# Two layers of cross-attention and mixture-of-experts on one core: values in the gram products, transposed context, slot tables for the first and last batches

**Profile.** One profiled execution on the slowest core, in us unless ns is written; L12 is line 12 of the kernel. 1 busy time (PEld: TensorE's weight loads), 2 busy tenths in 40 slices (PEclk: granted clock), 3 DMA queues, 4 the chain that ended last, 5 costly groups with the idle time before them and its releaser, 6 DMA issues.

```text
span 1186.7 us, 30593 instructions
## 1 busy us (share of the span) xinstructions
PE 1121.3 (94%) x11200; PEld 1004.1 (85%) x11200; DVE 825.6 (70%) x2368; ACT 727.2 (61%) x2193; POOL 289.8 (24%) x394
## 2 busy tenths in 40 slices
PE   4999999999999999999999999999999999999664
PEld 2998989889898988989898898989889898989443
DVE  2555577777777777777777777777777777767564
ACT  3656485674848567484856748485674848565423
POOL 2101231321313132131313213131321313130321
PEclk9999999999999999999999999999999999999776
DMA  3000000000000000000000000000000000000000
GB/s 146 8 4 9 1 12 1 14 1 12 1 2 9 0 12 0 11 1 2 9 0 12 0 11 1 2 9 0 12 0 11 1 4 3 0 9 1 6 3 3
DMA packets 14154, 10.14 MB, mean 9 GB/s; under 512 B 3616, under 2 KB 13856, under 8 KB 13984
## 3 DMA queue, kind: packets, MB, share of 16 engines
q1 hardware_dynamic: 14112, 9.57, 2.6%
HBM read 8.52 MB, written 1.05 MB: 8 GB/s over the span
## 4 chain that ended last, share of the span: by engine, by line
PE 76%; DVE 11%; ACT 5%; issue 5%; POOL 2%; DMA 0%; DVEq 0%; POOLq 0%; ACTq 0%; SPq 0%
PE core_bank L411 22%; PE core_bank L409 18%; PE layer_bank L421 6%; PE pre_bank L490 4%; ACT A L734 3%; PE layer_bank L663 2%; PE layer_bank L674 2%; DVE F L856 2%; PE layer_bank L574 2%; PE layer_bank L646 2%; PE layer_bank L580 2%; PE pre_bank L459 2%; PE pre_bank L421 1%; DVE moe L1114 1%; PE layer_bank L562 1%
## 5 line engine op out<-in xcount | busy, mean ns | idle before, releaser
L411 PEld LDWEIGHTS core_bank<-F,EE 128*128 128x128 f32 x2560 | 319.1, 191 | 52.4 <-DVE F L856 28.3
L411 PE MATMUL core_bank<-F,EE 128*128 128x128 f32 x2560 | 359.3, 279 | 3.6 <-DVE F L856 1.8
L409 PE MATMUL core_bank<-E_work 128*128 128x128 f32 x2048 | 279.7, 279 | 7.2 <-DVE F L856 7.0
L409 PEld LDWEIGHTS core_bank<-E_work 128*128 128x128 f32 x2048 | 250.2, 192 | 26.9 <-issue 18.9
L724 ACT ACTIVATE EE<-core_bank 128x512 f32<-128x512 f32 x320 | 187.5, 606 | 69.3 <-PE core_bank L409 67.8
L856 DVE SCALAR_TENSOR_TENSOR F<-E_work,core_bank 128x512 f32<-128x512 f32 x256 | 169.5, 678 | 22.6 <-ACT EE L724 22.3
L728 ACT ACTIVATE E_work<-core_bank 128x512 f32<-128x512 f32 x256 | 152.5, 605 | 42.7 <-PE core_bank L411 40.8
L1160 POOL TENSOR_TENSOR A<-A,rinv 128x512 f32<-128x512 f32 x64 | 66.5, 1040 | 210.7 <-DVE rinv L888 210.7
L734 ACT ACTIVATE P<-S,negmax 128x128 f32<-128x128 f32 x256 | 99.0, 390 | 15.0 <-DVE negmax L1082 15.0
L1140 POOL TENSOR_TENSOR rstd_q<-mv_q,const_eps 128x1 f32<-128x1 f32 x16 | 3.0, 189 | 334.6 <-DVE mv_q L864 334.6
L409 PE MATMUL core_bank<-E_first 128*128 128x128 f32 x512 | 72.0, 281 | 0.5
(11 more groups left out here) (206 smaller groups left out, 2132.6 us busy)
## 6 DMA issues: line engine op xcount, KB each, us to landing
packed<-weights_dram SPq DMA_DIRECT2D x1, 3577.0 KB, 13.5
x_pre<-x_dram SPq DMA_DIRECT2D x16, 64.0 KB, 1.7
ctx_pre<-ctx_dram SPq DMA_DIRECT2D x16, 64.0 KB, 1.7
x_post<-x_dram SPq DMA_DIRECT2D x16, 64.0 KB, 1.9
ctx_post<-ctx_dram SPq DMA_DIRECT2D x16, 64.0 KB, 1.8
out_dram<-x SPq DMA_DIRECT2D x16, 64.0 KB, 1.5
packed<-weights_dram SPq DMA_DIRECT2D x1, 387.0 KB, 3.5
mask_post<-mask_dram SPq DMA_DIRECT2D x16, 16.0 KB, 1.7
```

Of the source, the lines that this page charges most:

```text
L409: last = mm(out, src[:, hd, :], src[:, hd, :], start=True, stop=True)
L411: last = mm(out, EE[:, hd, :], F[:, hd, :], start=True, stop=True)
```

**Timings so far.**

| what | value |
|---|---|
| median of 3 runs | 1190.33 us (1188.81 to 1190.39) |
| the profiled execution, its own time | 1188.48 us |
| its span, first to last instruction | 1186.7 us |
| granted TensorE clock, mean | 0.979 of full |
| busy: PE / PEld / DVE / ACT / POOL | 1121.3 / 1004.1 / 825.6 / 727.2 / 289.8 us |
| HBM read, written | 8.52 MB, 1.05 MB |

**Task.**

```python
# layer 0, per batch b and head h; xn = layernorm(x)
q, k, v = xn @ Wq + bq, ctx @ Wk + bk, ctx @ Wv + bv      # heads of width 8
A = softmax(q_h @ k_h.T)                                  # 128 x 128
scale = 1 / max(sum(A, axis=-2))
V = scale * A.T
for _ in range(6):
    KV = A @ V
    V = 0.25 * V @ (13 I - KV @ (15 I - KV @ (7 I - KV)))
X = A @ V @ (A @ v_h)
x1 = x + concat(X) @ Wo + bo
x2 = x1 + moe0(layernorm(x1))        # 16 experts, grouped top 4, swiglu, and a shared one
# layer 1
q, k, v = layernorm(x2) @ Wq.T + bq, ctx @ Wk.T + bk, ctx @ Wv.T + bv
x3 = x2 + concat(softmax(where(mask, q_h @ k_h.T / sqrt(8), -1e9)) @ v_h) @ Wo.T + bo
out = x3 + moe1(layernorm(x3))       # 8 experts, top 2, squared relu, and a shared one
```

**Change tried.** The products A v leave their own step: the values stand as 8 more columns behind each head's transposed A, so that each gram product has 136 columns and gives A A^T and A v together, three heads to a bank, in six parts instead of four; the transposed A v that `finish` needs is now turned in the next core pass. The heads of a batch are taken in another order in E. The context is given to the kernel already transposed, and its two transposes go. The first pass (`before` of batch 0) and the last one (core 15, `finish` of 14 and 15, `second` of 13, 14 and 15 in one pass of 240 half slots) have tables of their own, and other banks; the tables of the steady passes are new too. The exponential's table is loaded at the start, x of batch 0 is loaded ahead of the weights, and the normalisation uses another DVE instruction, in which the reciprocal root is a broadcast operand.

```diff
+GRAM = 3
+GRAMS = -(-HEADS // GRAM)
...
+LAST = 240
...
+        A, A_T = sb("A", HEADS, P), sb("A_T", HEADS, P + DH)
...
+        def head_at(k):
+
+            return GROUP * (k % GROUPS) + k // GROUPS
+
+        def gram_part(t):
+
+            return range(GRAM * t, min(GRAM * (t + 1), HEADS))
+
+        def gram_bank(t, first):
+            return [*spare, *pre_bank][t] if first else pre_bank[t % 2]
+
+        def grams_for(g):
+
+            return -(-(GROUP * (g + 1)) // GRAM)
...
-        def pipeline(engine, core, before, finish, second):
-
-            def body(c, has_core=True, has_before=True, has_finish=True, has_second=True, wide=False):
+        def pipeline(engine, at, at_head, at_last, core, before, finish, second):
+
+            def head(c):
+                for h in range(LAST):
+                    before(c + 1, h, at_head["before"], True)
+
+            def body(c, has_finish=True, has_second=True):
                 for h in range(HALVES):
-                    if has_core:
-                        core(c, h)
+                    core(c, h, at)
                     if has_second:
-                        second(c - 2, h, wide, has_before)
+                        second(c - 2, h, at, False)
                     if has_finish:
-                        finish(c - 1, h, wide)
-                    if has_before:
-                        before(c + 1, h, wide)
-
-            body(-1, has_core=False, has_finish=False, has_second=False, wide=True)
+                        finish(c - 1, h, at, False)
+                    before(c + 1, h, at, False)
+
+            def last(c):
+                for h in range(LAST):
+                    if h < HALVES:
+                        core(c, h, at)
+                    second(c - 2, h, at_last["second0"], True)
+                    second(c - 1, h, at_last["second1"], True)
+                    second(c, h, at_last["second2"], True)
+                    finish(c - 1, h, at_last["finish0"], False)
+                    finish(c, h, at_last["finish1"], True)
+
+            head(-1)
             body(0, has_finish=False, has_second=False)
             body(1, has_second=False)
             body(2)
             with engine.Fori(3, B - 1) as c:
                 body(c)
-            body(B - 1, has_before=False)
-            body(B, has_core=False, has_before=False, wide=True)
-            body(B + 1, has_core=False, has_before=False, has_finish=False, wide=True)
-
-
-
+            last(B - 1)
 
         spare = [*core_bank, bank[2]]
         scores0_bank = [bank[1], bank[2], *pre_bank]
...
+        def up1_bank(i, last):
+            return [*pre_bank, bank[2]][i] if last else bank[2 - i % 2]
+
+        def down1_bank(i, last):
+            return [bank[1], *pre_bank][i] if last else bank[1 + i % 2]
+
+        def finish_bank(i, last):
+            return core_bank[i] if last and i < 2 else bank[0]
...
         PE_AT = {
-            "before.x_ctx_T": (12,), "before.qkv": (17,), "before.scores": (25,), "before.A_T": (45, 55, 59, 62,),
-            "before.A_v": (64,), "before.colsum_T": (68,), "before.Av_turned": (70,), "before.scale": (70,),
-            "before.gram": (72, 74, 76, 79,), "finish.u_E": (1, 8, 14, 18,), "finish.u_turned": (4, 10, 17,),
-            "finish.out": (21,), "finish.xn_T": (29,), "finish.logits": (33,), "finish.up_gate": (42, 52,),
-            "finish.up_linear": (45, 60,), "finish.up_shared": (63,), "finish.hidden_T": (70, 73, 75,),
-            "finish.down": (79,), "second.x_ctx_T": (4,), "second.qkv": (6,), "second.scores": (9,),
-            "second.P_T": (41, 45, 48, 50,), "second.P_v": (53,), "second.out": (55,), "second.xn_T": (63,),
-            "second.logits": (64,), "second.up": (65, 68, 72,), "second.down": (75, 77, 78,),
+            "core.Av_turned": (5,), "before.x_T": (15,), "before.qkv": (18,), "before.scores": (23,),
+            "before.A_T": (43, 48, 51, 52,), "before.colsum_T": (65,), "before.scale": (69,),
+            "before.gram": (70, 71, 72, 73, 74, 75,), "finish.u_E": (1, 7, 15, 19,), "finish.u_turned": (4, 12, 17,),
+            "finish.out": (26,), "finish.xn_T": (32,), "finish.logits": (37,), "finish.up_gate": (39, 49,),
+            "finish.up_linear": (48, 56,), "finish.up_shared": (64,), "finish.hidden_T": (68, 72, 73,),
+            "finish.down": (79,), "second.x_T": (3,), "second.qkv": (5,), "second.scores": (9,),
+            "second.P_T": (37, 44, 49, 50,), "second.P_v": (53,), "second.out": (56,), "second.xn_T": (62,),
+            "second.logits": (65,), "second.up": (69, 70, 71,), "second.down": (74, 76, 79,),
...
         POOL_AT = {
-            "second.root_bo": (5,), "second.mask_k": (13,), "before.mask_k": (15,),
-            "second.normalise": (20, 24, 26, 27,), "before.normalise": (27, 31, 36, 39,), "finish.x_bo": (15,),
-            "finish.root": (18,), "finish.combine": (56, 57,), "second.root3": (56,), "second.fill": (6,),
-            "before.root": (5,),
+            "second.root_bo": (3,), "second.mask_k": (27,), "before.mask_k": (28,),
+            "second.normalise": (49, 58, 60, 63,), "before.normalise": (59, 60, 62, 64,), "finish.x_bo": (43,),
+            "finish.root": (53,), "finish.combine": (68, 70,), "second.root3": (70,), "second.fill": (25,),
+            "before.root": (28,),
+        }
+        HEAD_PE_AT = {
+            "before": {
+                "before.x_T": (230,), "before.qkv": (230,), "before.scores": (230,),
+                "before.A_T": (231, 232, 233, 234,), "before.gram": (234, 235, 236, 237, 238, 239,),
+                "before.colsum_T": (238,), "before.scale": (239,),
+            },
...
+            "finish1": {
+                "finish.u_E": (103, 135, 157, 163,), "finish.u_turned": (103, 135, 158,), "finish.out": (165,),
+                "finish.xn_T": (165,), "finish.logits": (177,), "finish.up_gate": (182, 183,),
+                "finish.up_linear": (182, 188,), "finish.up_shared": (198,), "finish.hidden_T": (214, 216, 217,),
+                "finish.down": (220,),
+            },
+            "second2": {
...
                 sp.dma_start(x_pre[:], x_d[p]).then_inc(x_pre_loaded, 16)
-                wait_prior(sp, pre_T_ready, p)
-                sp.dma_start(ctx_pre[:], ctx_d[p]).then_inc(ctx_pre_loaded, 16)
+                if isinstance(p, int) and p == 0:
+                    sp.dma_start(W[:, 0:FIRST], w_d[:, 0:FIRST]).then_inc(first_loaded, 16)
+                wait_prior(sp, qkv0_ready, p)
+                sp.dma_start(ctxT_pre[:], ctxT_d[p]).then_inc(ctx_pre_loaded, 16)
 
...
-            def transpose_x_ctx(p):
+            def transpose_x(p):
                 pe.wait_ge(pre_xn_ready, p + 1)
-                wait_prior(pe, E_first_ready, GROUPS * p)
+                wait_prior(pe, E_first_ready, GRAMS * p)
...
                 wait_prior(pe, scores1_copied, GROUPS * (p - 3) + 1)
-                turn(pre_bank[0][:, 0:P], xn_pre[:], ident)
-                pe.wait_ge(ctx_pre_loaded, 16 * p + 16)
-                turn(pre_bank[0][:, P:2 * P], ctx_pre[:], ident).then_inc(pre_T_ready, 1)
+                turn(pre_bank[0][:, 0:P], xn_pre[:], ident).then_inc(pre_T_ready, 1)
...
-            def apply_A(p):
-                pe.wait_ge(A_T_copied, GROUPS * p + GROUPS)
-                apply_transposed(pre_bank[0], v0, A_T).then_inc(AvT_ready, 1)
-
-            def turn_Av(p):
-                pe.wait_ge(AvT_copied, p + 1)
-                turn(pre_bank[0][:, P:2 * P], AvT_next[:], ident).then_inc(Av_ready, 1)
+            def turn_Av(c):
+                pe.wait_ge(E_first_ready, GRAMS * (c + 1))
+                turn(pre_bank[0][:, P:2 * P], Av_next[:], ident).then_inc(AvT_ready, 1)
 
...
-            def gram(p, g, wide):
-                if wide:
-                    pass
-                elif g == 0:
-                    pe.wait_ge(Av_copied, p + 1)
-                elif g == 1:
+            def gram(p, t, first):
+                if t == 0:
+                    pe.wait_ge(A_T_copied, GROUPS * p + GROUPS)
+                if t == 1 and not first or t == GRAMS - 1 and first:
                     pe.wait_ge(scale_copied, p + 1)
-                else:
-                    pe.wait_ge(E_first_ready, GROUPS * p + g - 1)
-                for j in range(GROUP):
-                    a_t = A_T[:, GROUP * g + j, :]
-                    last = mm(before_bank(g, wide)[:, P * j:P * (j + 1)], a_t, a_t, start=True, stop=True)
+                if t > 1 and not first:
+                    pe.wait_ge(E_first_ready, GRAMS * p + t - 1)
+                for i, k in enumerate(gram_part(t)):
+                    n = head_at(k)
+                    last = mm(gram_bank(t, first)[:, (P + DH) * i:(P + DH) * (i + 1)], A_T[:, n, 0:P], A_T[:, n, :], start=True, stop=True)
                 last.then_inc(gram_ready, 1)
...
+            activation = nc.scalar.activation
+            act.wait_ge(pool_consts, 1)
+            activation(held_act[:], const_eps[:], ACT.Exp)
```

(83 more changed lines are left out.)

379 lines of the change are left out of this document (230 added, 149 removed).

**Estimate beforehand.** TensorE was taken to bound the steady passes, dependent steps the end. Gains of 20 us in the passes, 8 at the end and 4 in the first pass sum to 32, from 1190.3 to about 1158 us; range 1145 to 1172.

**After the run.** New time over old: 0.9674, so faster.

The changed kernel takes 1150.84 us (median of 4 runs, 1149.42 to 1151.54) against 1189.57 us for the kernel before on the same chip: a ratio of 0.9674, 95% interval 0.9657 to 0.9691, 38.7 us less. Its profiled execution took 1150.28 us, with a span of 1148.5 us.

The account below looks back on a forecast made before the run.

Parts of the forecast that it names:

- the sum of 32 us: Whole kernel: 20 us from 15 preparing passes, 8 at the end, 4 in the first pass, giving about 1158 us.
- the step that what leaves TensorE shortens every pass: Steady passes: TensorE, busy 317.3 of 320 us, sets the time; net 1.4 us a pass, about 20 over 15.
- The A v term: Steady passes: A v products cost 9.3 us for 272 records, so 32 a pass leaving TensorE saves 1.09 us.
- The context's transposes: Steady passes: dropping the context's two transposes on TensorE saves (2.6 + 2.5)/9 = 0.57 us a pass.
- The wider gram products: Steady passes: 136 columns for 128 make gram products, 4.22 us a pass, one sixteenth dearer, 0.26 us.
- The length and number of passes: Steady passes: 600 us hold nine turns of each context, so a pass lasts 66.7 us; 15 passes prepare a batch.
- The strongest way to slower: Steady passes: TensorE waits 2.5 us for E's six parts and GpSimd, 37 us in all, 1195 us; slower chance 0.05.
- The last pass: End chain: putting finish 15 first shortens its 49 us part mixed with second 14 by a sixth, 8 us, estimated.
- The first pass: First pass: the A v step, table load and wait for weights leave the chain, estimated at 4 us.

**Why the prediction was right, and where its terms were off.**

The forecast was 1158 us, from 1145 to 1172: TensorE bounds the steady passes, so its removed work would come off in full (20 us), the last pass would give 8 and the first 4. The kernel took 1150.8 us. The time lay in the range and the gain came mostly where it was looked for, but the steady passes gained more than the work that left them, and the sum of 32 us for 38.7 lay as close as it did in part because its errors cancel.

**The main cause.** The steady passes became shorter: passes 0 to 14 took 987.1 us instead of 1014.4, 27.3 of the 38.2 us that the span lost. Two parts of the change did that together. The 16 A v products of each batch left TensorE: with those alone put back into the changed kernel it took 1166.5 us, 15.7 us more, 1.07 us a pass. And the order was fitted to the work that is left: with the steady tables of before and all the new work the kernel took 1173.9 us, 23.0 us more. The two amounts overlap and must not be added. With the A v products under the new tables the passes took 1002.4 us, 12.0 less than before; with the new work under the old tables 1010.0, 4.4 less; with both 27.3 less. With the scale matmul placed two half slots later among the old tables the kernel took 1179.0 us and its passes 1017.5, 3.1 more than before. So the step that what leaves TensorE shortens every pass held under the new tables and hardly under the old ones, where other waits took its place.

**The A v term** (1.09 us a pass) was right under the new tables: 1.07 measured. A group of packed 32-column products, 32 records in one run, has busy time close to what the stream pays for it.

**The context's transposes** were taken at 0.57 us a pass. That term was too large: the context transposed alone made the kernel before 3.6 us faster (2.5 to 5.0), 0.11 us for each of 32 transposes, and its steady pass 0.10 us shorter. The forecast had divided the busy time of a group of single records, each 273 ns long, where the next record starts 0.11 us later. What they are worth under the new tables was not measured.

**The wider gram products** were taken at one sixteenth more, 0.26 us. In the changed kernel's timeline six records of 136 columns take 0.70 us and two take 0.23, so 32 take 5 x 0.70 + 0.23 = 3.7 us; 32 of 128 columns at 0.112 take 3.6. About 0.15 us: right in kind, a small term.

**The length and number of passes.** 66.7 us came from nine turns in 600 us; the period is 69.3 us. It moved no term by more than a few per cent.

**The order of the steady passes** was left out of the sum, and that is the largest miss. Of the 2.0 us a pass, 1.07 is A v and 0.10 to 0.22 the transposes, less 0.15 for the gram products; the other 0.9 to 1.0 us, 13 to 15 us in 15 passes, stands in no term of the forecast. It agrees with the run that has the A v products back under the new tables, where a pass is 0.93 us shorter than before. It looked as if nothing could be there, since PE was busy 317.3 of 320 us, and the changed kernel is idle as much, 2.9 us. The time lies in short gaps that the modelled ends of matmuls cover: counted from each start to the next over six passes, the 320 records of a pass's core products take 39.2 us before, 38.1 in the changed kernel and 38.1 with the A v products put back. The list of waits does not show them: between 170 and 1000 us it has 4.7 us for TensorE before and 5.2 in the changed kernel. The change also took steps out of the way from A to E, since the gram products no longer wait for A v and its turn. Under the old tables, with that shorter way in place, a pass was only 0.41 us shorter than before, so the new tables are needed for the 0.9 us; whether they would give it without the shorter way was not tested.

**What did not give it.** The norm of a layer takes 0.35 us when GpSimd rests and 1.05 to 1.12 us when a GpSimd product runs beside it. The changed kernel shows both, in the last pass, first one that collides:

```profile
1099.74 1.04 POOL L1327 TENSOR_TENSOR hidden<-hidden,combine 128x512 f32<-128x512 f32 x1
1099.80 1.12 DVE L1014 SCALAR_TENSOR_TENSOR xn<-x,mv,rstd 128x128 f32<-128x128 f32 x1 [0.36 <-POOL rstd L1292]
```

then one that does not:

```profile
1085.66 0.35 DVE L1014 SCALAR_TENSOR_TENSOR xn<-x,mv,rstd 128x128 f32<-128x128 f32 x1 [0.93 <-POOL rstd L1292]
```

Both instructions of the first pair end within 0.15 us of each other. Before, the median of 32 norms was 1053 ns and all between 180 and 1000 us were slow; after it is 353, with 12 of 25 still slow there, because GpSimd's products moved to other places. The Trainium skill, "SBUF — State Buffer", section "SBUF: two separate sides", says that a VectorE instruction in a two-port mode, or with two SBUF inputs beside a GpSimd one that reads SBUF, contends with GpSimd for a shared port pair; the first to start holds it as an exclusive lock and the other one blocks. The trace agrees, for both forms of the norm. But TensorE was not held by it before: the list of its waits between 170 and 1000 us has none for a norm there and 5.2 us in the changed kernel. With GpSimd's table alone undone the norms were slow again (median 1120 ns) and TensorE waited 4.8 us for them, no more. That kernel took 1214.4 us for another reason, GpSimd waiting 4.27 us for a variance while the masked keys stood behind it.

**The strongest way to slower** was E in six parts with TensorE waiting 2.5 us a pass for VectorE and GpSimd, ending at 1195 us. It did not happen with the tables of the change, but such waits are real. With the old steady tables and the scale placed two half slots later, TensorE waited 19.9 us in 830 for F, the matrix that VectorE forms between two products of the core, and the kernel took 1179.0 us; with GpSimd's old table a pass took 4.7 us more and the kernel was slower than before. The tables decide between 1150 and 1214 us with the same work.

**The last pass** was to give 8 us behind core 15. It gave 5.7 there, 80.4 us instead of 86.1, and 7.4 from the first F of core 15 to the end, 133.7 instead of 141.1. With the old order in the last pass and all else new that stretch took 141.2 us again, so the order gave it; the kernel took 1155.2 us, only 4.4 more, because it was ahead by 3.1 us when it came there, with the same instructions and a clock that rose earlier in the first pass. Part of the 7.4 us goes with the clock at the end: the mean granted clock of the stretch is 0.83 with the old order and 0.87 with the new one. Two kernels with the same new last pass show the size that this can have: the one with the old steady tables had 0.84 and took 136.4 us, the one that also has the scale two half slots later had 0.87 and took 133.3. The forecast named only the order of the steps.

**The first pass** was to give 4 us and gave 1.4. The values stood 3.2 us earlier (the addition of their bias starts at 7.59 us instead of 10.83), but then the 24 gram records that the new head places before the turn of the column sums hold it back on TensorE: in the kernel before the copy of the scale starts at 28.36, in the changed one at 29.25. They start 0.227 us apart, against 0.116 from 27.8 us on, which is the distance of the steady passes at full clock. How long the slow stretch lasts differs between executions: with the old order in the last pass, and so with the same first pass, it ended at 24.8 us, the scale came at 27.67 and the first pass gave 3.0 us. What leaves the front of a chain is not yet off its end.

**What cancelled.** Up to the first F of core 15 the passes gave 29.4 us for the 20 of the sum: 13 to 15 us that no term held came on top, and the transposes were 5 to 7 too dear. From there to the end it was 7.4 us for 8, in the first pass 1.4 for 4. That the sum came within 7 us is partly luck.

**Something the change gave away.** Its new form of the norm costs: with the old form put back the kernel took 1146.7 us, 4.1 us less by the medians and 3.1 by the marks of one execution each.

**What to carry to other kernels.**

Price a removed matmul by the distance to the next start, not by the group's busy time or mean, and do not take an engine that is 99% busy as free of waits: a pass of 69.3 us held 0.9 us beside the work that was taken out. When work leaves a schedule that is fixed in program order, expect little until the order is fitted again: here the new work gave 4.4 us of the passes under the old tables and 27.3 under new ones. Check the queue of the least busy engine too, since one operation whose input comes late holds all that stands behind it.

**What the runs showed of the hardware.**

- A norm of 128x128 on VectorE took 0.35 us alone and 1.05 to 1.12 us beside a GpSimd product of 128x512 (1.04 us), as a tensor_scalar and as a scalar_tensor_tensor with a broadcast second operand alike.
- A wait of TensorE can cost more than itself. With GpSimd's old table, windows of one pass around the wait of 2.5 us (length; busy us of PE, PEld, DVE, ACT, POOL; granted clock, DMA share, GB/s):

```profile
570.00:575.00 5.00, 5.00 (x77) 4.66 (x73) 2.90 (x8) 2.37 (x7) 0.97 (x2) 1.00 0.00 0
575.00:579.00 4.00, 1.54 (x26) 1.15 (x16) 1.49 (x4) 1.44 (x4) 3.64 (x6) 1.00 0.00 0
579.00:583.00 4.00, 3.94 (x19) 2.44 (x20) 1.96 (x6) 0.06 (x1) 0.37 (x2) 0.57 0.00 0
583.00:587.00 4.00, 4.00 (x60) 3.68 (x59) 3.75 (x9) 3.67 (x15) 0.00 (x0) 1.00 0.06 16
```

  TensorE is busy 1.54 of 4 us, then the granted clock is 0.57 for 4 us, most of them at 1.2 GHz, then 1.00 again (2.4 GHz). The same follows each of the 13 waits of 2.52 us in this trace; behind two of them the clock stayed low for 6.8 us instead of 3.4, and those passes took 73.4 us instead of 72.0. The shorter waits of the changed kernel, at most 0.4 us each, left the clock at 1.00 from 34.8 to 1082.7 us. The Trainium skill, "TensorE: Matmul & The Clock Gate", section "HAM oscillation — how this bites in real kernels", describes waits of some 3 to 5 us for a DMA that send the array back to the lower clock in each turn of a loop. The trace agrees that a wait does so once a pass; here one of 2.5 us was enough.
- 136 columns of f32 instead of 128 cost 0.117 us a record instead of 0.111, about in proportion; values that ride behind an operand already in place cost about 0.15 us a pass, against 1.07 us for products of their own.
- The first pass of the same program is not the same in each execution: the scale's copy started at 29.25 us where the gram records ran 0.227 us apart up to 27.8 us, and at 27.67 where they did so only up to 24.8. With the clock at 1.00 in the steady passes such records start 0.116 us apart.
